# First layer norm of a vision-tower kernel normalised on ScalarE, with the attention stage's instructions in another order

**Profiler page.** One profiled execution on the slowest core, in us unless ns is written; L12 is line 12 of the kernel. 1 busy time (PEld: TensorE's weight loads), 2 busy tenths in 40 slices (PEclk: granted clock), 3 DMA queues, 4 the chain that ended last, 5 costly groups with the idle time before them and its releaser, 6 DMA issues. The chain is left out here.

```text
span 1067.8 us, 18985 instructions
## 1 busy us (share of the span) xinstructions
PE 818.2 (77%) x5754; PEld 724.4 (68%) x5754; DVE 680.5 (64%) x2022; ACT 361.8 (34%) x871; POOL 453.1 (42%) x443
## 2 busy tenths in 40 slices
PE   2789999999999964136999999248799964679980
PEld 2778898788888854025999988246577742568980
DVE  3378887888877853686877874026889865224440
ACT  3333333333333310033434542145344410334540
POOL 1012233432324322847533441214678867145642
PEclk7789999999999976556999999577899986689995
DMA  5200644466610000620334531670022212246654
GB/s 180 70 26 2 185 135 125 121 184 176 166 36 19 10 17 19 234 80 25 107 108 115 160 73 14 116 167 1 9 51 51 54 43 68 64 79 101 111 82 116
DMA packets 82214, 93.42 MB, mean 87 GB/s; under 512 B 12851, under 2 KB 76573, under 8 KB 82073
## 3 DMA queue, kind: packets, MB, share of 16 engines
q1 hardware_dynamic: 64089, 76.67, 25.1%
q0 software_dynamic: 18048, 15.81, 9.5%
HBM read 48.52 MB, written 46.27 MB: 89 GB/s over the span
## 5 line engine op out<-in xcount | busy, mean ns | idle before, releaser
L2222 POOL DMA_INDIRECT sum_rows<-r_ow,r_xg x44 | 67.9, 1543 | 77.8 <-ACT r_ow L2135 38.3
L661 POOL TENSOR_SCALAR ve<-mv 111x2 f32<-111x2 f32 x33 | 7.2, 219 | 157.6 <-DVE mv L710 156.4
L2156 POOL DMA_INDIRECT sent_rows<-r_x,r_slot x44 | 61.0, 1386 | 19.0 <-issue 19.0
L1092 POOL DMA_INDIRECT yg<-y_rows,to_gather x24 | 24.9, 1036 | 88.1 <-issue 87.2
L674 POOL TENSOR_TENSOR shared<-shared,sinv 111x444 f32<-111x444 f32 x33 | 30.8, 950 | 69.7 <-DVE sinv L757 69.7
L1277 ACT ACTIVATE h_whole<-c_h,b1T 128x296 f32<-128x296 f32 x64 | 32.3, 504 | 72.3 <-PE c_h L2478 72.0
L404 PE MATMUL a_o<-PT,Vbd 74*128 74x296 f32 x132 | 50.1, 463 | 8.3 <-DVE OT_low L767 7.1
L765 DVE CAST OT_high<-a_o 128x296 fp32r<-128x296 f32 x66 | 30.5, 462 | 35.0 <-PE a_o L404 35.0
L578 ACT ACTIVATE PT<-a_pt 74x296 f32<-74x296 f32 x66 | 27.1, 411 | 72.5 <-PE a_pt L397 72.5
L2442 DVE TENSOR_TENSOR r_xT_low<-r_bank,r_xT_high 128x256 fp32r<-128x256 f32 x44 | 18.7, 425 | 51.1 <-ACT r_xT_high L2116 51.0
L1116 POOL DMA_INDIRECT acc_rows<-ow,to_scatter x24 | 38.2, 1590 | 28.4 <-DVE ow L1474 21.7
(11 more groups left out here) (378 smaller groups left out, 2696.1 us busy)
## 6 DMA issues: line engine op xcount, KB each, us to landing
sent_rows<-blank SPq DMA_DIRECT2D x12, 1855.0 KB, 12.1
fc_rows<-in_L_ffn_fc1s_dram SPq DMA_DIRECT2D x8, 1024.0 KB
fc_rows<-in_L_ffn_fc2s_dram SPq DMA_DIRECT2D x8, 1024.0 KB
x_in<-in_x_dram SPq DMA_DIRECT2D x10, 648.0 KB
r_xg<-sent_rows SPq DMA_DIRECT2D x44, 132.5 KB, 2.3
out_dram<-sum_rows SPq DMA_DIRECT2D x1, 2368.0 KB, 10.1
y_rows<-shared SPq DMA_DIRECT2D x11, 198.0 KB, 2.1
acc_rows<-shared SPq DMA_DIRECT2D x11, 192.0 KB, 2.1
```

The costliest lines, as they stand in the source:

```text
L2156: nc.gpsimd.indirect_dma_start(out=sent_rows[:, :], out_offset=bass.IndirectOffsetOnAxis(ap=slot[0:rows, k, j:j + 1], axis=0), in_=x3[0:ro ...
L2222: nc.gpsimd.indirect_dma_start(out=sum_rows[:, :], out_offset=bass.IndirectOffsetOnAxis(ap=xg[n % NIN][:, D:D + 1].bitcast(I32), axis=0), ...
```

**Old kernel.**

| | before |
|---|---|
| time, median of 3 (range) | 1068.3 us (1068.02 to 1071.12) |
| profiled execution: time, span | 1069.57 us, 1067.8 us |
| busy in the span: TensorE, VectorE, ScalarE, GpSimd | 77%, 64%, 34%, 42% |
| TensorE busy in 100:150 and 200:250 us | 46.58 and 46.87 of 50 us |
| VectorE, ScalarE, GpSimd busy in 200:250 us | 39.45, 18.57, 18.10 us |
| granted TensorE clock in 100:350 us | 1.00 |

**Computes.**

```python
def _layernorm(x, axis=-1, eps=1e-05):
    m = jnp.mean(x, axis=axis, keepdims=True)
    v = jnp.var(x, axis=axis, keepdims=True)
    return (x - m) / jnp.sqrt(v + eps)

# x: 64 images of 3 x 96 x 96; 37 tokens of width 256 for each image
h = _L0_tok_ref(x, W, b, cls_token, pos_embed)            # patches @ W.T + b, class token, positions
h = h + _L0_attn_ref(_layernorm(h), Wq, bq, Wk, bk, Wv, bv, Wo, bo)   # 16 heads of 64, one shared K and V
h = h + _L0_ffn_ref(_layernorm(h), gate_w, ln_w, ln_b, fc1s, b1s, fc2s, b2s)
#   in _L0_ffn_ref: scores = softmax(xf @ gate_w.T); the rows that an expert takes are normalised again
...
```

**Change tried.** It reorders the step on all four engines, and moves one operation:

- the tail's first norm (`xn1`) is applied by two ACT instructions (scale and bias) in place of two DVE ones; DVE makes the bias, minus mean times the inverse deviation, in one small new instruction;
- DVE takes the first softmax inverse between the shifts, the first tail norm's statistics behind the inverses, the logits' shift behind the third copy of values, and lays out the values (`Vbd`) ahead of the second tail norm `yn`;
- GpSimd takes the tail's inverse deviation behind the first two scalings of the probabilities;
- PE puts the transposes of `xn1` and the gate product behind the front's transposes, each behind further transposes and products of the attention.

```diff
@@ -181,6 +181,7 @@
+    shift1 = sb("shift1", [R, 2])
...
@@ -434,6 +435,18 @@
                     mm.then_inc(emb_done, 1)
                 if attend:
                     prob_transposes(0)
+                    prob_transposes(1)
+                    values_of(0)
+                    prob_transposes(2)
+                    values_of(1)
+                if front:
+                    pe.wait_ge(emb_out, f + 1)
+                    pe.wait_ge(xn_made, 2 * (f + 1))
+                    for tile in range(2):
+                        for k in range(2):
+                            mm = nc.tensor.transpose(ring[0][:, k * GT + tile * R:k * GT + (tile + 1) * R],
+                                                     xn[:, tile, k * P:(k + 1) * P], const.ident[0:R, 0:R])
+                    mm.then_inc(xnT_done, 1)
                 if tail:
                     pe.wait_ge(h1_made, min(g, NG) if isinstance(g, int) else g)
                     if not front:
@@ -445,8 +458,8 @@
                                                      xn1[:, tile, k * P:(k + 1) * P], const.ident[0:R, 0:R])
                     mm.then_inc(xn1T_done, 1)
                 if attend:
-                    prob_transposes(1)
-                    values_of(0)
+                    prob_transposes(3)
+                    values_of(2)
                 if tail:
                     pe.wait_ge(xn1T_out, t + 1)
                     for tile in range(2):
@@ -455,20 +468,6 @@
                                                   xn1T[:, k, tile * R:(tile + 1) * R], w_gate[:, k, :],
                                                   start=(k == 0), stop=(k == 1))
                     mm.then_inc(lg_done, 1)
-                if attend:
-                    prob_transposes(2)
-                    values_of(1)
-                if front:
-                    pe.wait_ge(emb_out, f + 1)
-                    pe.wait_ge(xn_made, 2 * (f + 1))
-                    for tile in range(2):
-                        for k in range(2):
-                            mm = nc.tensor.transpose(ring[0][:, k * GT + tile * R:k * GT + (tile + 1) * R],
-                                                     xn[:, tile, k * P:(k + 1) * P], const.ident[0:R, 0:R])
-                    mm.then_inc(xnT_done, 1)
-                if attend:
-                    prob_transposes(3)
-                    values_of(2)
                 if front:
                     pe.wait_ge(xnT_out, f + 1)
                     if not attend:
@@ -584,23 +583,31 @@
                     for j in range(3):
                         exp_of(j)
                     pt_copy(0)
+                    pt_copy(1)
                 if tail:
-                    act.wait_ge(xn1T_done, t + 1)
-                    nc.scalar.activation(xn1T[:, :, :].rearrange("p k t -> p (k t)"), ring[1][:, 0:2 * GT],
-                                         ACT.Copy).then_inc(xn1T_out, 1)
-                if attend:
-                    pt_copy(1)
+                    act.wait_ge(ln1_shift, t + 1)
+                    act.wait_ge(xn1T_done, t)
+                    act.wait_ge(res_made, t)
+                    for tile in range(2):
+                        nc.scalar.activation(xn1[:, tile, :], h1[fp][:, tile, :], ACT.Identity,
+                                             bias=shift1[:, tile:tile + 1],
+                                             scale=rstd1[:, tile:tile + 1]).then_inc(xn1_made, 1)
+                if attend:
                     pt_copy(2)
-                if tail:
-                    act.wait_ge(lg_sub, t + 1)
-                    nc.scalar.activation(lexp[:, :, :], lexp[:, :, :], ACT.Exp).then_inc(lg_exp, 1)
                 if front:
                     act.wait_ge(xnT_done, f + 1)
                     act.wait_ge(q_done, 4 * f)
                     nc.scalar.activation(xnT[0][:, :, :].rearrange("p k t -> p (k t)"), ring[0][:, 0:2 * GT],
                                          ACT.Copy).then_inc(xnT_out, 1)
+                if tail:
+                    act.wait_ge(xn1T_done, t + 1)
+                    nc.scalar.activation(xn1T[:, :, :].rearrange("p k t -> p (k t)"), ring[1][:, 0:2 * GT],
+                                         ACT.Copy).then_inc(xn1T_out, 1)
                 if attend:
                     pt_copy(3)
+                if tail:
+                    act.wait_ge(lg_sub, t + 1)
+                    nc.scalar.activation(lexp[:, :, :], lexp[:, :, :], ACT.Exp).then_inc(lg_exp, 1)
                 if front:
                     q_out(0)
                 if attend:
@@ -664,8 +671,6 @@
 
             def step(pool, g, half, par, attend, front, tail):
                 f, fp, t = g + 1, 1 - par, g - 1
-                if tail:
-                    rstd_of(mv1, ve1, rstd1, ln1_var, ln1_eps, ln1_rstd, t)
 
                 def scale(j):
                     pool.wait_ge(s_inv, 3 * g + j + 1)
@@ -676,6 +681,9 @@
                 if attend:
                     scale(0)
                     scale(1)
+                if tail:
+                    pool.wait_ge(xn1_made, 2 * t)
+                    rstd_of(mv1, ve1, rstd1, ln1_var, ln1_eps, ln1_rstd, t)
                 if front:
                     rstd_of(mv0, ve0, rstd0, ln0_var, ln0_eps, ln0_rstd, f)
                 if attend:
@@ -777,18 +785,14 @@
                     for j in range(3):
                         patch_low(f, j)
                 if attend:
-                    for j in range(3):
-                        shift(j)
+                    shift(0)
+                    shift(1)
+                    inverse(0)
+                    shift(2)
+                    inverse(1)
                 if tail:
                     dve.wait_ge(h1_made, t + 1)
                     norm_stats(h1[fp], stats1, mv1, ln1_stat, ln1_var, t)
-                if attend:
-                    inverse(0)
-                    inverse(1)
-                if tail:
-                    dve.wait_ge(xn1T_done, t)
-                    dve.wait_ge(res_made, t)
-                    normalise(xn1, h1[fp], mv1, rstd1, ln1_rstd, xn1_made, t)
                 if front:
                     dve.wait_ge(emb_done, f + 1)
                     if not attend:
@@ -798,11 +802,25 @@
                                             both(table[:, :]), ALU.add).then_inc(emb_out, 1)
                     dve.wait_ge(emb_out, f + 1)
                     norm_stats(h0, stats0, mv0, ln0_stat, ln0_var, f)
+                if tail:
+                    dve.wait_ge(ln1_rstd, t + 1)
+                    nc.vector.scalar_tensor_tensor(shift1[:, :], mv1[:, :, 0], -1.0, rstd1[:, :], ALU.mult,
+                                                   ALU.mult).then_inc(ln1_shift, 1)
                 if attend:
                     o_copy(0)
                 if front:
                     dve.wait_ge(xnT_done, f)
                     normalise(xn, h0, mv0, rstd0, ln0_rstd, xn_made, f)
+                if attend:
+                    o_copy(1)
+                if front:
+                    dve.wait_ge(xnT_out, f + 1)
+                    dve.wait_ge(kv_done, f)
+                    high, low = (v[:, :, :].rearrange("p k t -> p (k t)") for v in xnT)
+                    nc.vector.tensor_tensor(low, ring[0][:, 0:2 * GT], high, ALU.subtract).then_inc(xnT_low, 1)
+                if attend:
+                    inverse(2)
+                    o_copy(2)
                 if tail:
                     dve.wait_ge(lg_done, t + 1)
                     dve.wait_ge(lg_exp, t)
@@ -811,20 +829,9 @@
                     dve.wait_ge(lg_max, t + 1)
                     nc.vector.tensor_tensor(lexp[:, :, :], lv, spread(lmax[:, :], NE),
                                             ALU.subtract).then_inc(lg_sub, 1)
-                if attend:
-                    o_copy(1)
-                if front:
-                    dve.wait_ge(xnT_out, f + 1)
-                    dve.wait_ge(kv_done, f)
-                    high, low = (v[:, :, :].rearrange("p k t -> p (k t)") for v in xnT)
-                    nc.vector.tensor_tensor(low, ring[0][:, 0:2 * GT], high, ALU.subtract).then_inc(xnT_low, 1)
-                if attend:
-                    inverse(2)
                 if tail:
                     dve.wait_ge(xn1_made, 2 * (t + 1))
                     norm_stats(xn1, stats2, mv2, ln2_stat, ln2_var, t)
-                if attend:
-                    o_copy(2)
                 if front and there(g + 2):
                     for j in (1, 2):
                         sort_pixels(dve, nc.vector.tensor_copy, j, g + 2, half + 1, par)
@@ -842,6 +849,12 @@
                                                 b_k2[rows, 0:1], None, ALU.add).then_inc(k_out, 1)
                 if attend:
                     o_copy(5)
+                if front:
+                    for n, (b0, b1) in enumerate(((0, 4), (4, IPG))):
+                        dve.wait_ge(vt_done, 2 * f + n + 1)
+                        nc.vector.tensor_tensor(Vbd[fp][:, b0:b1, :],
```

(35 more changed lines are left out.)

**Effect.** The edit saved 0.6% of the run time.

The changed kernel takes 1062.68 us (median of 4, 1061.42 to 1065.47) against 1069.34 us (median of 4, 1068.02 to 1071.12): a ratio of 0.994, with a 95% interval of 0.9914 to 0.9966. It is faster by some 6.7 us.

What follows compares the result with a forecast made beforehand. The prediction took TensorE, busy some 94% of the steady steps, as the bound. It summed 0.4 us a step to 3.6 us over nine full steps, less some 0.3 us: 1068.3 - 3.3, forecast 1064.9 us, 8 in 10 within 1059.5 to 1069.5.

Steps and rivals of the forecast that it cites:

- TensorE bounds the stage: Steady steps: TensorE is busy some 94% at the full granted clock; a new order can win only its short waits.
- VectorE comes to the embedding's sum 1.2 us earlier, and the transposes of `xn` follow: Behind the embedding product: the sum begins 1.2 us earlier than 226.10, the transposes at about 228.8 instead of 230.00.
- Of these 1.2 us only 0.1 us reaches the queries: Ahead of the queries: xn1's transposes, copy and 1.1 us gate product hold them until near 231.5, against 231.62 before.
- Laying out the values first saves 0.3 us a step: Ahead of the next patches: laying out the values first takes away TensorE's wait of 0.3 us a step.
- Left out of the sum: The sum: 0.4 us a step, 3.6 us in nine full steps, less some 0.3 us in the last: 1068.3 - 3.3.
- The clock was taken to stay at 1.00: Steady steps: TensorE was described at the full granted clock; the forecast has no term for a fall.
- The last steps were taken to pay 0.3 us for one more hop between engines: Last step, tail alone: it pays some 0.3 us for one more hop between engines.
- The size, 1064.9 us: Whole kernel: 1064.9 us predicted; faster by over 0.3% has 0.51, within 0.3% 0.33, slower by over 0.3% 0.16.

**Why the prediction was right, and where it was not.**

**The main cause.** The kernel became 6.7 us faster (1069.34 to 1062.68 us). In the profiled executions the first stage ends 6.4 us earlier (the first long GpSimd operation of the next stage starts at 429.99 in place of 436.40 us), and it is the sum of two gains and a loss.

- A full step lost 1.05 us at the full clock (32.58 to 31.53 us). Two of the moves carry that: the tail's first norm applied on ScalarE (0.5 us a step alone: 32.05 us) and the values laid out ahead of the second tail norm (0.45 us alone: 32.12 us). With these two alone, all else in its old order, a step takes 31.6 us.
- The rest of the new order is worth less than 0.1 us a full step at the full clock, and it brings the falls of the clock: in five of nine full steps TensorE ran at 1.2 GHz for 3.4 us, 1.5 us each, some 7.6 us given back. Over the eight steps between the second and the last embedding sum, eight times 1.05 us less four falls of 1.5 us leave 2.4 us; the traces show 2.0 us (260.4 and 258.4 us). The fifth fall takes 1.3 us of that back, so full steps account for well under 1 us of the 6.4.
- The larger part lies outside of them: 3.8 us in the one step that attends and has a tail but no front (25.89 to 22.11 us), 0.8 us ahead of the first full step's embedding product, and 1.2 us behind the step without a front. The 3.8 us come with the new order and not with the two moves: the four kernels with the old order took 25.5 to 26.4 us in this step, the changed one and the two built on it without work in the waits 22.1 to 22.2 us. In the traces TensorE's first transposes there waited 4.48 us for the scaled probabilities before and 2.00 us after, as VectorE makes the first softmax inverse between the shifts and no longer behind all of them and the tail's statistics. No run moved the inverses alone, so that reading is not shown by a run of its own, and the other 1.3 us were not taken apart; the mean granted clock of the step was 0.71 before and 0.77 after.

**TensorE bounds the stage: right.** What was taken out of its waits came off the step, and what was added where it was busy (13 transposes ahead of the embedding product) lengthened the step by 1.4 us.

**VectorE comes to the embedding's sum 1.2 us earlier, and the transposes of `xn` follow: right.** The sum started 1.26 us behind the embedding product before, and 0.04 us after; the transposes came 5.16 us behind it, then 3.96 us.

**Of these 1.2 us only 0.1 us reaches the queries, as `xn1`'s transposes, their copy and the gate product now stand ahead of them: right in kind, and 0.2 us in size** (6.81 to 6.58 us). The old order would have kept more: with the norm on ScalarE and nothing else changed, the queries start 6.31 us behind the product. Even there 0.7 us of the 1.2 us are lost: the sum starts 1.05 us earlier, but ScalarE's two new instructions (1.09 us) stand ahead of its first copy of probabilities, and VectorE waits 0.96 us for the first product with the values before it can make `xn`.

**Laying out the values first saves 0.3 us a step: mis-sized, it is 0.45 us.** The prediction read the idle time of PE's products, 0.29 us. In the trace a group of products ends later than its weight loads (0.48 us against 0.25 us for three transposes of probabilities), so a wait looks shorter on the products; the weight loads stood idle for 0.48 us at the same place, and the move gave 0.45 us.

**Left out of the sum: the stretch from the queries to the output product,** which became 0.37 us shorter (10.48 to 10.11 us). Before, the fourth product with the values waited 0.15 us for the third copy of values (weight loads idle at 234.65), which VectorE made behind the logits, the inverse and a norm's statistics; the changed kernel shows no wait in the same stretch. Of the rest, 0.14 us lies between the starts of the first two pairs of query products (0.44 us apart before, 0.30 after); why was not looked for. Beside the two moves alone (10.41 us here, 6.30 us ahead of the queries) the new order gains 0.3 us in this stretch and loses 0.3 us ahead of the queries.

**The clock was taken to stay at 1.00, as it did before, and the sum has no term for it: this step failed.** It fell right behind the waits that follow the embedding product, where the weight loads were busy for 1.18 us of 4 us in place of 2.36 us. Filling those waits with transposes that nothing reads brought the clock back to 1.00 in all full steps, and the kernel to 1054.26 us, 8.4 us faster than the changed one. The same transposes put where TensorE is busy did not: four of nine full steps still ran into a fall. Of eight profiled kernels (one execution each), the three with these waits empty showed falls in the steady steps, the five with work in them none. The Trainium skill, "TensorE: Matmul & The Clock Gate", section "A second HAM failure mode: psum-queue depth-cycling", tells of a kernel whose short idles between groups of products made the clock go to and fro; the traces here agree, with no single wait of over 1.18 us ahead of any of the five falls, and none of over 0.82 us ahead of the first.

**The last steps were taken to pay 0.3 us for one more hop between engines: wrong in sign.** The step without a front gained 3.8 us and what stands behind it 1.2 us.

**The size, 1064.9 us, came out within 2.3 us of the measured time by errors against each other; that is luck.** A full step at the full clock was taken 0.6 us too long, some 6 us over nine steps, and the short steps some 6 us too long; the falls give back 7.6 us of that. In the profiled executions the stages behind then lost 2.3 of the 6.4 us; what they lost it to was not looked for. The spread between executions is as large as these terms: in 25 runs the kernel before took 1063.62 to 1077.02 us.

**What to carry to other kernels.**

Before work is moved out of a wait of TensorE's, ask what is left in it: here three or four waits of 0.5 to 1.0 us standing together went with falls of the clock, and full steps of two lengths under one program were the sign of it. Small products of no use, put where TensorE waits anyway, are a quick test, and here they were a gain of 8.4 us; put where it is busy they cost 1.4 us a step and cured nothing. Undo a bundle of moves part by part, and read the short steps at the ends of a pipeline as well as the steady ones: here two moves carried the gain of the full steps, while the others nearly cancelled there, cost the falls, and gained 3.8 us in one step that the prediction had not looked at.

**What the runs showed of the hardware that was not expected.**

- The granted clock fell to 0.5 for 3.4 us (1.5 us of a step) behind four waits of the weight loads, 0.74, 0.46 to 0.52, 0.82 to 1.03 and 0.69 to 1.18 us, that lay within 4.5 us, in a stretch where PE is busy for 94% of the time. Not every step with these waits had a fall: five of nine did. Why one step and not the next was not settled.
- In two kernels with the same waits and a longer step (the changed one with the values laid out late, 32.0 us, and the one with the transposes ahead of the embedding product, 32.9 us) the clock stayed down for 6.8 us in some steps, which cost 2.7 to 3 us each. Why it stayed down longer there was not tested.
